# One fp32 product for the output projection in an eight-core Mamba-2 and FFN layer

**Trace summary.** One profiled execution on the slowest core, in us unless ns is written; L12 is line 12 of the kernel. 1 busy time (PEld: TensorE's weight loads), 2 busy tenths in 40 slices (PEclk: granted clock), 3 DMA queues, 4 the chain that ended last, 5 costly groups with the idle time before them and its releaser, 6 DMA issues. The chain is left out here.

```text
span 588.8 us, 7642 instructions; the slowest of 8 cores (579.7 to 588.8 us)
## 1 busy us (share of the span) xinstructions
PE 494.8 (84%) x2551; PEld 404.9 (69%) x2551; DVE 443.9 (75%) x672; ACT 394.7 (67%) x686; POOL 352.2 (60%) x216
## 2 busy tenths in 40 slices
PE   3859599889998999899899989989998998357626
PEld 2748477667876878687688768777876886246524
DVE  2498569966788597869768786976887476699994
ACT  3935956487869668876967788696869645434441
POOL 2424164628774866677387748738774865457661
PEclk9978989898998999999999999998999999759758
DMA  8435444446755665675556547665562516535520
GB/s 205 154 137 155 144 140 164 134 147 195 208 171 192 205 234 173 206 228 201 193 188 214 200 156 237 202 213 191 196 181 80 178 37 157 183 96 163 179 62 18
DMA packets 35926, 98.91 MB, mean 168 GB/s; under 512 B 3760, under 2 KB 10288, under 8 KB 34864
## 3 DMA queue, kind: packets, MB, share of 16 engines
q1 hardware_dynamic: 35888, 98.43, 52.2%
HBM read 98.08 MB, written 0.33 MB: 167 GB/s over the span
## 5 line engine op out<-in xcount | busy, mean ns | idle before, releaser
L744 POOL TENSOR_TENSOR w_lo<-w_raw,w_hi 128x1024 fp32r<-128x1024 f32 x72 | 178.7, 2483 | 145.6 <-ACT w_hi L315 145.6
L490 DVE SCALAR_TENSOR_TENSOR conv<-bank,par,conv 128x511 f32<-128x511 f32 (+2 forms) x192 | 143.1, 745 | 14.3 <-ACT conv L323 9.7
L62 PE MATMUL bank<-x_hi,w_hi 128*128 128x512 f32 (+1 forms) x324 | 131.8, 407 | 11.2 <-DVE x_lo L594 9.7
L64 PE MATMUL bank<-x_hi,w_lo 128*128 128x512 f32 (+1 forms) x324 | 125.7, 388 | 0.0
L63 PE MATMUL bank<-x_lo,w_hi 128*128 128x512 f32 (+1 forms) x324 | 125.0, 386 | 0.0
L749 POOL TENSOR_TENSOR wo_lo<-wo_raw,wo_hi 128x512 fp32r<-128x512 f32 x62 | 81.8, 1326 | 52.0 <-ACT wo_hi L354 52.0
L529 DVE TENSOR_TENSOR x_tok<-bank,w_tab 128x512 f32<-128x512 f32 x64 | 44.1, 688 | 88.6 <-PE bank L854 88.6
L323 ACT ACTIVATE conv<-bank,par 128x512 f32<-128x512 f32 x64 | 49.7, 777 | 68.9 <-PE bank L64 68.9
L62 PEld LDWEIGHTS bank<-x_hi,w_hi 128*128 128x128 f32 x324 | 62.9, 194 | 22.0 <-issue 9.6
L315 ACT ACTIVATE w_hi<-w_raw 128x1024 fp32r<-128x1024 f32 x72 | 75.5, 1048 | 3.1 <-PE bank L64 2.5
L328 ACT ACTIVATE conv<-conv 128x512 f32<-128x512 f32 x72 | 45.2, 628 | 42.2 <-DVE conv L490 42.1
(11 more groups left out here) (153 smaller groups left out, 909.2 us busy)
## 6 DMA issues: line engine op xcount, KB each, us to landing
w_raw<-in_w_tiles SPq DMA_DIRECT2D x72, 512.0 KB, 4.8
f_raw<-in_w_ffn SPq DMA_DIRECT2D x48, 448.0 KB, 4.3
wo_raw<-in_w_out SPq DMA_DIRECT2D x64, 256.0 KB, 4.1
scores<-cum_rows SPq DMA_DIRECT2D x8, 1024.0 KB, 5.8
x_tok<-in_w_ffn SPq DMA_DIRECT2D x4, 896.0 KB, 5.5
b_tok<-in_w_ffn SPq DMA_DIRECT2D x3, 896.0 KB, 5.8
f_base<-in_w_ffn SPq DMA_DIRECT2D x3, 896.0 KB, 5.9
w_raw<-in_w_ffn SPq DMA_DIRECT2D x3, 448.0 KB, 7.5
```

The lines of the kernel that those rows point to most:

```text
L62: nc.tensor.matmul(dst, st_hi, mv_hi, start=first, stop=False)
L64: return nc.tensor.matmul(dst, st_lo, mv_hi, start=False, stop=last)
L490: return nc.vector.scalar_tensor_tensor(out=acc, in0=src[:, lo - d:lo - d + n], scalar=par, in1=acc, op0=ALU.mult, op1=ALU.add)
L744: nc.gpsimd.tensor_tensor(w_lo[m % SPLIT][:, :], w_raw[m % RAW][:, :], w_hi[m % SPLIT][:, :].bitcast(F32), ALU.subtract).then_inc(w_lo_don ...
```

**Timings so far.**

- time, median of 2 runs: 589.81 us (589.25 to 590.38)
- the profiled execution's own time: 590.53 us
- its span on the slowest core (core 2): 588.8 us
- spans of the eight cores: 579.7 to 588.8 us
- mean granted TensorE clock of the cores: 0.928 to 0.947

**Computes.**

```python
y = (Y_diag + Y_off).reshape(b, s, H, P) + hs * D[None, None, :, None]
g = y.reshape(b, s, INTER) * jax.nn.silu(gate)
gg = g.reshape(b, s, G, INTER // G)
gg = gg * jax.lax.rsqrt(jnp.mean(gg * gg, axis=-1, keepdims=True) + EPS)
out = gg.reshape(b, s, INTER) * norm_w
attn = jnp.einsum('bsi,oi->bso', out, out_proj_w)      # INTER = 8192, o = 512
x = _layernorm(x + attn)
x = _layernorm(x + _L0_ffn_ref(x, ...))                # silu(x W1) * (x W3), times W2
```

**Change tried.** The output weights and the transposed gated tokens stay whole in fp32. `mm3` becomes one fp32 matmul for each pair. The three kinds of buffers for the weights (raw, high, low, four of each) become one kind of eight, loaded by DMA and read by TensorE directly; the first four loads are issued at the same place as before, and each later one still four pairs ahead, but it waits for the product eight pairs back to be done. The splits of the weights on ScalarE, GpSimd and (for the last two pairs) VectorE go, as does VectorE's low part of the gated tokens. In the tail ScalarE reads out the transposed tokens right behind its copy of the last state, ahead of `square`.

```diff
-    RAW, SPLIT, WO = 3, 2, 4
+    RAW, SPLIT, WO, WO_AHEAD = 3, 2, 8, 4
-    wo_raw = [sb(f"wo_raw{i}", [P, HID]) for i in range(WO)]
-    wo_hi = [sb(f"wo_hi{i}", [P, HID], F32R) for i in range(WO)]
-    wo_lo = [sb(f"wo_lo{i}", [P, HID], F32R) for i in range(WO)]
+    wo = [sb(f"wo{i}", [P, HID]) for i in range(WO)]
-    gT_hi = [sb(f"gT_hi{i}", [P, QP, CHUNK], F32R) for i in range(2)]
-    gT_lo = [sb(f"gT_lo{i}", [P, QP, CHUNK], F32R) for i in range(2)]
+    gT = [sb(f"gT{i}", [P, QP, CHUNK]) for i in range(2)]
...
         def load_wo(j):
             if j >= WO:
-                sp.wait_ge(wo_lo_done, j - WO + 1)
-            sp.dma_start(wo_raw[j % WO][:, :], w_out[j]).then_inc(ld_wo[j % WO], 16)
+                sp.wait_ge(pe_out, j - WO + 1)
+            sp.dma_start(wo[j % WO][:, :], w_out[j]).then_inc(ld_wo[j % WO], 16)
...
-        for j in range(WO):
+        for j in range(WO_AHEAD):
             load_wo(j)
...
-                if jo + WO < PAIRS:
-                    load_wo(jo + WO)
+                if jo + WO_AHEAD < PAIRS:
+                    load_wo(jo + WO_AHEAD)
...
-        def wo_split_hi(j):
-        def wo_split_lo(j):
-        def gT_split_lo(q):
-        def gT_split_hi(q):
+        def gT_out(q):
             act.wait_ge(pe_gT, q + 1)
             if q >= 2:
                 act.wait_ge(pe_out, QP * (q - 1))
             for i in range(QP):
-                last = nc.scalar.activation(gT_hi[q % 2][:, i, :], ps_misc[:, i * P:(i + 1) * P], ACT.Copy,
+                last = nc.scalar.activation(gT[q % 2][:, i, :], ps_misc[:, i * P:(i + 1) * P], ACT.Copy,
                                             scale=norm_w(q * QP + i))
-            last.then_inc(gT_hi_done, 1)
+            last.then_inc(gT_done, 1)
...
-        for j in range(WO_REST, PAIRS - QP):
-            wo_split_hi(j)
         state_copy(QUADS - 1)
-        for j in range(PAIRS - QP, WO_DVE):
-            wo_split_hi(j)
+        gT_out(QUADS - 1)
         square(QUADS - 1)
-        gT_split_hi(QUADS - 1)
-        for j in range(WO_DVE, PAIRS):
-            wo_split_hi(j)
         early_hi(range(EARLY))
...
         early_weights(range(2))
-        gT_split_lo(QUADS - 1)
         mean_square(G - 1)
-        for j in range(WO_DVE, PAIRS):
-            dve.wait_ge(wo_hi_done, j + 1)
-            nc.vector.tensor_tensor(wo_lo[j % WO][:, :], wo_raw[j % WO][:, :], wo_hi[j % WO][:, :].bitcast(F32),
-                                    ALU.subtract).then_inc(wo_lo_last, 1)
         early_weights(range(2, EARLY_POOL))
         out_add(G - 1)
...
         def from_state(q):
             pe.wait_ge(state_done, q + 1)
             if q >= 1:
-                pe.wait_ge(gT_lo_done, q)
+                pe.wait_ge(gT_done, q)
...
         def project_out(j):
             q, i, gi = j // QP, j % QP, j // PPG
-            if j < WO_DVE:
-                pe.wait_ge(wo_lo_done, j + 1)
-            else:
-                pe.wait_ge(wo_lo_last, j - WO_DVE + 1)
-            pe.wait_ge(gT_lo_done, q + 1)
+            pe.wait_ge(ld_wo[j % WO], 16 * (j // WO + 1))
+            pe.wait_ge(gT_done, q + 1)
             if j % PPG == 0 and gi >= 1:
                 pe.wait_ge(out_added, gi)
-            mm3(nc, ps_out[:, :], gT_hi[q % 2][:, i, :], gT_lo[q % 2][:, i, :], wo_hi[j % WO][:, :], wo_lo[j % WO][:, :],
-                j % PPG == 0, j % PPG == PPG - 1).then_inc(pe_out, 1)
+            nc.tensor.matmul(ps_out[:, :], gT[q % 2][:, i, :], wo[j % WO][:, :], start=j % PPG == 0,
+                             stop=j % PPG == PPG - 1).then_inc(pe_out, 1)
```

More of the change, by code:

```diff
@@ L187, in build_mixer @@
     pe_tab, pe_tab2, tab_done, cum_t_done, ecum_done = sems("pe_tab pe_tab2 tab_done cum_t_done ecum_done")
-    w_hi_done, w_lo_done, wo_hi_done, wo_lo_done, wo_lo_last = sems("w_hi_done w_lo_done wo_hi_done wo_lo_done wo_lo_last")
+    w_hi_done, w_lo_done = sems("w_hi_done w_lo_done")
     pe_proj, pe_w, pe_tok, pe_cb, pe_pair, pe_off, pe_gT, pe_out = sems(
@@ L196, in build_mixer @@
         "state_done skip_done diag_read off_read y_done sg_done g_done sq_done")
-    gT_hi_done, gT_lo_done, ss_done, ss_eps, rs_done, out_added = sems(
-        "gT_hi_done gT_lo_done ss_done ss_eps rs_done out_added")
+    gT_done, ss_done, ss_eps, rs_done, out_added = sems(
+        "gT_done ss_done ss_eps rs_done out_added")
     f_diff, f_abs, f_sign, dist_sum, ones_set, dist_pe, coeff_done, early_w_done, early_hi_done, early_lo_done = sems(
@@ L220, in build_mixer @@
     WO_REST = wo_units(PAIRS - 2)[-1] + 1
-    WO_DVE = PAIRS - 2
     def norm_w(j):
@@ L298, in _ @@
                          .rearrange("u p n -> p u n")).then_inc(ld_early[i], 16)
-        for j in range(WO_REST + WO, PAIRS):
+        for j in range(WO_REST + WO_AHEAD, PAIRS):
             load_wo(j)
@@ L452, in _ @@
             if j >= QP and j % QP == QP - 1:
-                gT_split_hi(j // QP - 1)
+                gT_out(j // QP - 1)
             if m == G:
@@ L465, in _ @@
                 exp_scores(j // PPG + 1)
-            for jo in wo_units(j):
-                wo_split_hi(jo)
             if j >= QP and j % QP == 2:
@@ L677, in _ @@
                 add_off(j // QP - 1)
-            if j >= QP and j % QP == 3:
-                gT_split_lo(j // QP - 1)
             if 0 <= j < PAIRS - PPG and j % PPG == 4:
@@ L745, in split_lo @@
                                     ALU.subtract).then_inc(w_lo_done, 1)
-        def wo_split_lo(j):
-            pool.wait_ge(wo_hi_done, j + 1)
-            nc.gpsimd.tensor_tensor(wo_lo[j % WO][:, :], wo_raw[j % WO][:, :], wo_hi[j % WO][:, :].bitcast(F32),
-                                    ALU.subtract).then_inc(wo_lo_done, 1)
         def gated(q):
@@ L790, in _ @@
                 split_lo(m + 2)
-            for jo in wo_units(j):
-                wo_split_lo(jo)
             if j >= QP and j % QP == 1:
@@ L799, in _ @@
                 rsqrt(j // PPG - 1)
-        for j in range(WO_REST, WO_DVE):
-            wo_split_lo(j)
         rsqrt(G - 1)
```

**After the run.** Slower: a run takes 0.77% more time than it did.

The changed kernel takes 595.75 us (median of 11 runs) against 591.05 us before (10 runs): ratio 1.0077, 95% interval 1.006 to 1.0093. By the ratio it is slower by 4.5 us. The medians hold one run before and two after that ran in a slower state, some 6 per cent longer; the ratio leaves them out.

A forecast was written before the change was run, and what follows sets the result against it. The prediction took TensorE to bound the pair loop, at about 5.7 us a pair. From 589.8 us, +8 in the loop and -5.5 in the tail gave about 592 us, range 584 to 599.

The forecast's parts named there:

- the loop loses about 8 us: Pair loop: one fp32 product holding TensorE longer adds 10.6 us, less about 2 and about 1 us, giving +8 us.
- the tail gives 5.5 us back: Tail: eight buffers and no split parts let the last four pairs start near 501.5, not 507.26; 5 to 6 us off.
- +10.6 us for the longer product: Pair loop: one fp32 product costs 0.19 us more on TensorE than three split products, over 56 pairs.
- -2 for handovers: Pair loop: about 2 us return where an fp32 group no longer hands over to a split one (0.31 against 0.23 us).
- -1 for waits: Pair loop, each group of heads: about 1 us of the added time disappears in the waits for ScalarE.
- Freed engines buy nothing: Mid-loop: idle GpSimd, ScalarE or VectorE time gains nothing; their 82 us (GpSimd) and 39 us (ScalarE) are mostly off the path.
- The chain named: Tail: ScalarE stands until 503.69 for a weight load awaiting its buffer, then splits transposed tokens; last four pairs start at 507.26.
- 6.9 us at half clock for the last four products: Tail: the last four pairs' fp32 products on TensorE may run at half clock, taking 6.9 us.
- VectorE's queue: Tail: VectorE's queued work was expected still to stand ahead of the last accumulation, at 512.96 before the change.

**Why the prediction of 592 us held, and where its steps were off.**

The prediction was that the loop loses about 8 us because TensorE is its bound, that the tail gives 5.5 us back, and that 592 us result, within 584 to 599 us. Measured were 595.75 us, ratio 1.0077 to the kernel before (1.006 to 1.0093). The direction was right and the time inside the range, but every term of the sum was off, and that the total came near is in part luck. For the loop the sum had +10.6 us for the longer product, -2 for handovers and -1 for waits, and nothing for the freed engines; measured were +6.7 in the steps without a wait, 0 for handovers, +3.1 at the group boundaries and +2.4 behind each group's fifth pair.

**The main cause: one fp32 product holds TensorE longer than the three it replaces.** The prediction said 0.88 against 0.69 us. It is 0.86 us, so a plain step, one pair's products to the next one's, grew from 5.72 to 5.88 us. With one fp32 product put into the kernel before, and nothing else changed, the time rose from 589.91 to 600.27 us and the loop by 10.2 us. With three fp32r products in the changed kernel the plain step went back to 5.72 us and the loop from 421.8 to 414.6 us (four cores of a second chip). The prediction charged the difference to all 56 pairs projected in the loop. It was paid in full at 42 of them, 6.7 us in sum; at the seven group boundaries and behind the seven fifth pairs TensorE waits for another engine, and the longer product falls into the wait. That TensorE sets the plain steps, and that 103 us less work of GpSimd and ScalarE buy nothing there, was right.

**The credit of 2 us for the handover between product kinds was wrong.** A split product behind fp32 transposes takes 0.32 in place of 0.23 us, and the prediction counted that as saved where the output product turned to fp32. But the transposes then took 0.44 us in place of 0.36, so the same 0.08 us stood one product earlier. All steps without a wait grew by about 0.16 us, those with transposes too (6.16 to 6.33 us), so nothing was saved there.

**At the group boundaries the wait shrank by the 1 us that was forecast, but the clock behind it was left out, and 3.1 us were lost.** ScalarE's chain leaves TensorE idle for 2.14 us at six of the seven boundaries before and 1.97 us after (2.8 and 2.5 us at the first). What the prediction did not ask is what the granted clock does behind it. On the slowest core of the kernel before three of the boundaries passed at full clock (9.3 us a step) and four fell to 1.2 GHz (10.7 to 10.9 us); in the changed kernel the last five fell on every core. With eight filler products in that idle time a boundary step took 9.27 us in either kernel (9.8 to 10.0 us at the first), and the changed kernel 585.68 us, less than the kernel before. What decides at which boundary the clock falls stays open: it fell more often with the fp32 product in the kernel before, but with GpSimd's sum held back (next paragraph) and the fp32 product still in place, two or three of seven steps took 9.3 us again.

**"Freed engines buy nothing" left out that they can cost something.** With the weight split out of GpSimd's queue, its sum of `y` moved under VectorE's subtraction of the scores. The two, and VectorE's next subtraction, took turns: 3.32 us in place of 1.28 and 1.69 in place of 0.61, and TensorE waited for `x_tok`, the input tokens that VectorE scales. So the step behind a group's fifth pair went from 6.71 to 7.09 us, 2.4 us over the loop. The longer product has no part in that: put alone into the kernel before, it made this step shorter (6.54 us), as it fills some of the wait. With GpSimd's sum held back until VectorE had passed, the step took 6.02 us and the loop 411.1 us (four cores of the second chip), 10.7 us below that of the changed kernel and 1.6 us above that of the kernel before. So the statement was wrong both ways. In the changed kernel VectorE, which has fewer low parts to make, starts its large subtraction 2.25 us ahead of TensorE's transposes in place of 1.38 us, and without the overlap that lead shortens the step to 6.02 us even with the fp32 product; the overlap, about 1.1 us a step, took more than that away.

**The tail gave 6.6 us, not 5.5.** The chain named was the right one: the last projections start 1.9 us behind the transposes in place of 8.0 us (7.2 us in the mean of the cores). Two things behind it were wrong. The prediction took 6.9 us at half clock for the last four products; the pause ahead of them had shrunk from 7.4 to 1.3 us, and they ran at full clock, in 3.7 us. And VectorE's queue no longer held up the last accumulation, which followed the start of these products by 3.7 us in place of 5.7 us. The load on which ScalarE waited was not all: with six buffers for each kind of weight in the kernel before in place of four, the projections started 4.0 us nearer to the transposes, but these came 1.7 us later, and the time fell by 2.6 us only (587.28 against 589.91 us).

The loop's term was mis-sized, 12.3 us in place of 8. Together: 12.3 - 6.6 + 0.6 in the FFN and 0.2 at the start make 6.5 us for the mean core of the profiled executions; the ratio of the times gives 4.5 us.

**What to carry to other kernels.**

- Price a switch from split fp32r products to one fp32 product from start to start in a trace: here 0.86 against 0.69 us for 512 columns. It cost time in the loop, where TensorE sets the step, and gained time in the tail, where the engines that split stood in the way.
- Work taken off an engine with slack still moves what stands behind it in the queue. Look at what the moved instruction will run beside, above all a two-input operation of GpSimd beside one of VectorE.
- Where TensorE stands idle for about 2 us at regular places, look at the granted clock behind each of them, before counting such a wait as the only cost.

**What the hardware showed that I had not expected.**

- The same pause of 2.14 us was followed by full clock at one boundary and by half clock at the next, on one core and in one execution of the kernel before. Eight useless products in that pause made the loop of the changed kernel 8.5 us shorter.
- VectorE's and GpSimd's operations on two SBUF operands did not slow each other in proportion: the later one ended 1.14 us behind the end of the other (it takes 1.28 us alone), then 0.48 us (0.61 us alone), as if it had run only then.
- The 0.08 us at the change from an fp32 group to split products do not go away when an fp32 product follows: the transposes then take 0.44 us in place of 0.36.
- An fp32 product of 512 columns is recorded as two instructions of 0.59 us median each, whose starts give a hold of 0.86 us for both.
